# Second product of the first half of each transform step into SBUF, its two additions on GpSimd instead of VectorE

## The chip, the cores and the metric

One Trainium2 chip, one core. The time is the device time of the whole kernel in microseconds (us), the median of three executions: 278.72 us (277.25 to 278.85). A separate execution was profiled; all rows below come from it.

## The reference, cut to what matters

The input x has 4 sequences (batches) of 512 tokens and 128 channels. The kernel computes

```
h = layernorm(x) * (1 + ca) + sa          # ca, sa, ga, ...: from a small modulation product
x = x + ga * attn(h)                      # a Hyena layer, below
h = layernorm(x) * (1 + cb) + sb
x = x + gb * ffn(h)                       # mixture of 32 experts, top 6, and a shared one

attn:  res = conv3(h @ w_in.T + b_in)     # 3 groups of 128 channels: two gates x0, x1 and v
       for n in range(2):
           y = irfft(rfft(v, 1024) * rfft(h_filter[n], 1024))[:512]
           v = y * x_n
       return v.T @ w_out.T + b_out
```

All of it is float32. The change lies in the product of two spectra, `rfft(v) * rfft(h_filter[n])`, a complex product per frequency.

## The kernel before, in words

TensorE forms each transform as a product with a cosine and a sine table. Tables and data are split in a high and a low half of fewer bits, and three products (lines 1123 to 1125) stand for one.

The two long convolutions are worked off in four **steps** s = 0 to 3: convolution s // 2 of two batches at a time. In each step frequencies come in two **halves** kt = 0 and 1 of 128 each (so a step has two halves, and there are eight in all). A half runs like this:

- TensorE: `forward` writes the odd part to PSUM bank 5 (kt = 0) or 3 (kt = 1) and the even part to bank 4 or 2.
- ScalarE: `copy_odd` (line 602) copies the odd part to SBUF.
- VectorE: `fold` (lines 873, 874) forms even minus odd and even plus odd in the two banks. `multiply_spectra` multiplies the two banks, 128x1024, by the filter's `filt_c` into `y` in SBUF (line 904) and by `filt_s` back into the banks (line 907). `add_products` adds the crossed quarters of the second product to `y` (subtraction in line 914, addition in 915, 128x512 each) and raises the semaphore `y_done`.
- GpSimd (POOL in the rows): once `y_done` is high enough it forms sum and difference of the two sides of `y` (`even_odd`, lines 491 and 492), and after ScalarE has rounded each to `y_hi` (line 636) it forms the low halves `y_lo` (line 496). In the slots that CHUNKS_AT names it also splits a chunk of expert weights (`w_lo`, line 466, after ScalarE's `w_hi`, line 595).
- TensorE: `back` transforms `y_hi` and `y_lo` back, after both halves of the step.
- VectorE: `gate` (line 921) multiplies by the gate into v. For the next step TensorE turns v to tokens (line 1229), ScalarE rounds it to `tok_hi` (line 607) and VectorE forms `tok_lo` (line 892, `split_tokens`), which the next `forward` needs.

The projections that make v and the gates (`project`, and `outer_taps` in lines 863 and 865 on VectorE) are put between the steps.

Every engine works through one list written out by hand, in order, and waits on semaphores; there is no planner. Three orders matter here. GpSimd splits weight chunks 0 and 1 before it touches step 0. ScalarE does `y_hi` of half (0, 0) before `project` of the first two gates; in steps 2 and 3 it does `y_hi` of the previous step's remaining work, (1, 0) or (2, 0), before `tok_hi` of the coming step. VectorE in step 3 does the half (3, 0), then `gate`, a fold, the residual sum, the statistics (line 783) and Newton steps (lines 792 to 802) of the second layer norm, `xhat` (line 837), and only then the half (3, 1).

Besides `add_products`, `y_done` releases TensorE: `step_forward` may overwrite the banks of (s - 1, kt) once `y_done` is at least NK*(s - 1) + kt + 1 (NK = 2), and `attention_out(1)`, `logits(0)` and the first `gate_up` wait on it as well.

After the steps come the routing of the experts on VectorE (lines 949 to 991, one line of it the tensor_scalar 989) and four batches of 17 expert units each.

Of the kernel before, what the change touches and what calls it, by code (L numbers as in the profile page):

```python
# [31 lines left out]
ALU = mybir.AluOpType  # L32
# [3 lines left out]
P = 128  # L36
# [3 lines left out]
NK = NJ // 2  # L40
LH = L // 2
HB = B // 2
HW = HB * D
# [40 lines left out]
def build(nc, io, out):  # L84
    ctx = ExitStack()
    with ctx:
        def sem(name):
            return ctx.enter_context(nc.semaphore(name))

        def sb(name, shape, dt=F32):  # L90
            return ctx.enter_context(nc.sbuf_tensor(name, shape, dt))

        def overlay(region, *groups):

            got, most = {}, 0
            for group in groups:
                with ExitStack() as inner:
                    words = 0
                    for name, shape, dt in group:
# [57 lines left out]
        bias_col = sb("bias_col", [P, NT])  # L157
        rstd = sb("rstd", [P, NT])
        newton = sb("newton", [P, NT])
        c_t = sb("c_t", [P, B])  # L160
        silu_c = sb("silu_c", [P, B])
        sign = sb("sign", [P, B])
# [33 lines left out]
        filt_c, filt_s, pair_weights = filt["filt_c"], filt["filt_s"], filt["pair_weights"]  # L196
# [5 lines left out]
        y, even_odd, raw = small["y"], small["even_odd"], small["raw"]  # L202
# [34 lines left out]
        v_t, tok_hi_done, tok_lo_done, odd_mm, even_mm, odd_copied, folded_done, prod_done = (  # L237
            sem(n) for n in ("v_t", "tok_hi_done", "tok_lo_done", "odd_mm", "even_mm", "odd_copied", "folded_done",
                             "prod_done"))
        y_done, even_odd_done, y_hi_done, y_lo_done, inv_mm = (  # L240
            sem(n) for n in ("y_done", "even_odd_done", "y_hi_done", "y_lo_done", "inv_mm"))
# [76 lines left out]
        def slot(s, kt):  # L318

            return (NK * s + kt) % SLOTS  # L320
# [83 lines left out]
        def _(pool):  # L404
            gp = nc.gpsimd
# [51 lines left out]
            def split_weights(q):  # L457

                a, z = chunk_units(q)
                pool.wait_ge(w_hi_done, q + 1)  # L460
                over = z * 3 * D - (NU * 3 * D - SETUP_WORDS)
                if over > 0:
                    pool.wait_ge(even_mm, NK)
                if over > 2 * NJ * ORDER * D:
                    pool.wait_ge(proj_mm, GROUPS * B)
                gp.tensor_tensor(w_lo[:, a:z], w_stage[:, q % 2, 0:z - a], w_hi[:, a:z].bitcast(F32),  # L466
                                 ALU.subtract).then_inc(w_lo_done, 1)

            def split_h2(b):

                pool.wait_ge(h2_hi_done, b + 1)
                gp.tensor_tensor(h2_lo[:, b], h2[:, b], h2_hi[:, b].bitcast(F32),
                                 ALU.subtract).then_inc(h2_lo_done, 1)

            def routing_tables():

                pool.wait_ge(even_mm, NK * (STEPS + 1))
                link(gp.memset(group_max[:], BIG))
                link(gp.memset(masked[:, :, 0:E], 0.0))
                gp.memset(masked[:, :, E:E + 2], BIG).then_inc(tables_done, 1)  # L480
# [3 lines left out]
            for s in range(STEPS):  # L484
                for kt in range(NK):
                    q = NK * s + kt

                    pool.wait_ge(y_done, q + 1)
                    if q:
                        pool.wait_ge(y_lo_done, 2 * q)  # L490
                    gp.tensor_tensor(even_odd[:, 0], y[:, kt, 0], y[:, kt, 1], ALU.add).then_inc(even_odd_done, 1)  # L491
                    gp.tensor_tensor(even_odd[:, 1], y[:, kt, 0], y[:, kt, 1], ALU.subtract).then_inc(even_odd_done, 1)
                    for par in range(2):
                        pool.wait_ge(even_odd_done, 2 * q + par + 1)
                        pool.wait_ge(y_hi_done, 2 * q + par + 1)
                        gp.tensor_tensor(y_lo[:, slot(s, kt), par], even_odd[:, par],  # L496
                                         y_hi[:, slot(s, kt), par].bitcast(F32), ALU.subtract).then_inc(y_lo_done, 1)
                    for c in CHUNKS_AT.get((s, kt), ()):
                        split_weights(c)
                    if (s, kt) == (STEPS - 2, NK - 1):  # L500
                        routing_tables()
                    if (s, kt) == (STEPS - 1, 0):
                        split_h2(0)
# [267 lines left out]
        def _(dve):  # L771
            ve = nc.vector
# [95 lines left out]
            def fold(q, first_bank):  # L868

                folded = banks[:, first_bank:first_bank + 2]  # L870
                dve.wait_ge(even_mm, q + 1)
                dve.wait_ge(odd_copied, q + 1)
                ve.tensor_tensor(folded[:, 1], folded[:, 0], odd[:], ALU.subtract).then_inc(folded_done, 1)
                ve.tensor_tensor(folded[:, 0], folded[:, 0], odd[:], ALU.add).then_inc(folded_done, 1)
                dve.wait_ge(folded_done, 2 * q + 2)
# [19 lines left out]
            def multiply_spectra(s, kt, last_gate=None):  # L895

                n, q = s // 2, NK * s + kt
                folded = banks[:, STEP_EVEN[kt]:STEP_EVEN[kt] + 2]
                shape = [P, 2, 2 * HB, D]
                tiles = lambda a: a.rearrange("p i (r d) -> p i r d", d=D)  # L900
                f = lambda a: a[:, n, 2 * kt:2 * kt + 2].unsqueeze(2).to_broadcast(shape)
                if s:
                    dve.wait_ge(even_odd_done, 2 * (q - NK) + 2)
                ve.tensor_tensor(tiles(y[:, kt]), tiles(folded), f(filt_c), ALU.mult)  # L904
                if last_gate is not None:
                    gate(s - 1, last_gate)
                ve.tensor_tensor(tiles(folded), tiles(folded), f(filt_s), ALU.mult).then_inc(prod_done, 1)  # L907

            def add_products(s, kt):

                dve.wait_ge(prod_done, NK * s + kt + 1)
                quarter = lambda a: a.rearrange("p side (i c) -> p (side i) c", i=2)
                dst, src = quarter(y[:, kt]), quarter(banks[:, STEP_EVEN[kt]:STEP_EVEN[kt] + 2])
                ve.tensor_tensor(dst[:, 0:4:3], dst[:, 0:4:3], src[:, 1:3], ALU.subtract)
                ve.tensor_tensor(dst[:, 1:3], dst[:, 1:3], src[:, 0:4:3], ALU.add).then_inc(y_done, 1)  # L915

            def gate(s, b):

                by_parity = lambda a: a.rearrange("p (m par) -> p par m", par=2)
                dve.wait_ge(inv_mm, HB * s + b % HB + 1)  # L920
                ve.tensor_tensor(by_parity(v[:, b]), bank[6 + b % 2][:].rearrange("p (par m) -> p par m", par=2),  # L921
                                 by_parity(gates[:, s // 2, b]), ALU.mult).then_inc(v_done, 1)
# [34 lines left out]
            def route_groups(b):  # L957

                at = slice(b * NJ, (b + 1) * NJ)
                _, _, kept = route_tables(b)  # L960
                for t in range(b * NJ, (b + 1) * NJ):
                    last = ve.match_replace(kept[:, t - b * NJ], top8[:, t], group_max[:, t], -BIG)
                link(last)
                link(ve.tensor_scalar(group_in[:, at], kept[:, :, 0:N_GROUP], -BIG, None, ALU.is_equal))

            def route_masked(b):

                at = slice(b * NJ, (b + 1) * NJ)
                _, bias, _ = route_tables(b)
                grouped = lambda a: a.rearrange("p t (g s) -> p t g s", g=N_GROUP)  # L970
                chosen = group_in[:, at].bitcast(U32).unsqueeze(3).to_broadcast([P, NJ, N_GROUP, GS])
                link(ve.copy_predicated(grouped(masked[:, at, 0:E]), chosen, grouped(bias)))
# [21 lines left out]

            def fold_step(s, kt):

                if NK * s + kt:
                    dve.wait_ge(y_done, NK * s + kt)
                fold(NK + NK * s + kt, STEP_EVEN[kt])

            for m in range(HB):
# [5 lines left out]
            fold(1, FILTER_EVEN[1])  # L1007
            rotate(1)
            fold_step(0, 0)
            dve.wait_ge(filt_done, 2 * NK)  # L1010

            LAST = STEPS - 1
            for s in range(LAST):
# [22 lines left out]
                if 1 <= s:  # L1036
                    for m in step_projections(s + 1):
                        outer_taps(m)

            fold_step(LAST, 0)  # L1040
            multiply_spectra(LAST, 0)
            gate(LAST - 1, 0)
            add_products(LAST, 0)
            fold_step(LAST, 1)
            residual(0)
# [3 lines left out]
            gate(LAST - 1, 1)  # L1049
            multiply_spectra(LAST, 1)  # L1050
            add_products(LAST, 1)
            dve.wait_ge(tables_done, 1)
            for route in (route_maxima, route_groups, route_masked, route_experts, route_weights):
# [411 lines left out]
```

## Time and profile before

| | us | what it is |
|---|---|---|
| median of 3 executions | 278.72 | 277.25 to 278.85 |
| profiled execution, its time | 280.42 | 1.70 above the median |
| profiled execution, its span | 278.6 | first to last instruction; 1.8 lie around it |
| TensorE busy | 251.2 | 90% of the span |
| VectorE busy | 214.7 | 77% |
| GpSimd busy | 172.6 | 62% |
| ScalarE busy | 151.5 | 54% |

The granted clock of TensorE is 1.00 in every stretch. The steps fill the stretch from about 36 to 110 us; the experts run from there to the end. In a row of the timeline the bracket at the end tells how long the engine stood idle before the instruction and who released it.

### The profile page before, as it was taken

What the parts mean: (1) busy time and instruction counts of PE and PEld (TensorE: products, weight loads), DVE (VectorE), ACT (ScalarE), POOL (GpSimd) and SP (SyncE); (2) the same over time, 40 slices, a digit from 0 to 9 for tenths busy, and PEclk for the clock granted to TensorE, in tenths of its full rate; (3) what the DMA queues carried; (4) which work ended last, traced back from release to release, by engine and by line L of the source; (5) the groups of instructions that cost most, each with busy time, mean ns of one, the idle gap of its engine ahead of it and who ended that gap; (6) DMA issues with size and microseconds to landing.
All of it is one profiled execution on the core that took longest, in us unless ns stands there. A gap on an engine that the chain in (4) does not pass through costs nothing.

```text
span 278.6 us, 4449 instructions
## 1 busy us (share of the span) xinstructions
PE 251.2 (90%) x1305; PEld 204.3 (73%) x1305; DVE 214.7 (77%) x497; ACT 151.5 (54%) x286; POOL 172.6 (62%) x149
## 2 busy tenths in 40 slices
PE   1798798988999997978999989999979999999993
PEld 0776785785979975967787768786758888888871
DVE  0899799899999799796799579999377665666650
ACT  2289665765457125049984655544464554655450
POOL 1335977995978937084788745554555656655661
PEclk9999999999999999999999999999999999999999
DMA  4897003112020200298341254541398543348501
GB/s 151 199 410 289 0 1 68 47 56 58 2 56 2 58 0 0 69 184 157 103 95 40 87 152 114 144 119 49 83 159 165 153 132 114 94 131 144 121 0 38
DMA packets 18066, 28.17 MB, mean 101 GB/s; under 512 B 3193, under 2 KB 7934, under 8 KB 17534
## 3 DMA queue, kind: packets, MB, share of 16 engines
q1 hardware_dynamic: 17470, 23.74, 34.5%
q0 software_dynamic: 576, 4.19, 4.0%
q8 instruction: 9, 0.15, 0.2%
q14 instruction: 11, 0.09, 0.1%
HBM read 26.62 MB, written 1.31 MB: 100 GB/s over the span
## 4 chain that ended last, share of the span: by engine, by line
DVE 28%; POOL 25%; issue 22%; PE 12%; ACT 8%; DMA 2%; POOLq 1%; SPq 1%; DVEq 0%
POOL act_lo L516 23%; PE bank L1123 3%; PE bank L1125 3%; PE bank L1124 3%; DVE stats L783 2%; DVE y L904 2%; DMA x<-in_x 2%; DVE bank L907 2%; DVE act L1088 2%; ACT xhat L676 1%; DVE gates L863 1%; ACT v L584 1%; POOL w_lo L466 1%; DVE act L1092 1%; DVE v L921 1%
## 5 line engine op out<-in xcount | busy, mean ns | idle before, releaser
L516 POOL TENSOR_TENSOR act_lo<-act,act_hi 128x512 fp32r<-128x512 f32 x68 | 87.9, 1295 | 56.8 <-ACT act_hi L718 56.4
L1088 DVE TENSOR_TENSOR act<-bank,pair_weights 128x512 f32<-128x512 f32 x62 | 42.8, 690 | 30.4 <-PE bank L1125 22.0
L1123 PE MATMUL bank<-tok_hi,w_lo 128*128 128x512 f32 (+1 forms) x136 | 55.3, 407 | 3.3 <-DVE y L915 1.7
L729 ACT ACTIVATE bank<-bank 128x512 f32<-128x512 f32 x62 | 36.1, 582 | 39.5 <-PE bank L1125 39.3
L718 ACT ACTIVATE act_hi<-act 128x512 fp32r<-128x512 f32 x68 | 42.5, 625 | 26.4 <-DVE act L1092 25.2
L1125 PE MATMUL bank<-tok_hi,w_hi 128*128 128x512 f32 (+1 forms) x136 | 53.6, 394 | 0.0
L1124 PE MATMUL bank<-tok_lo,w_hi 128*128 128x512 f32 (+1 forms) x136 | 53.6, 394 | 0.0
L1092 DVE TENSOR_TENSOR act<-bank,act 128x512 f32<-128x512 f32 x62 | 42.9, 692 | 5.9 <-ACT bank L729 1.9
L1123 PEld LDWEIGHTS bank<-tok_hi,w_lo 128*128 128x128 f32 x136 | 25.6, 188 | 10.1 <-DVE act L1092 2.8
L1123 PE MATMUL bank<-act_hi,w_lo 128*128 128x512 f32 x68 | 27.8, 409 | 4.0 <-ACT moe_t L723 2.5
L1125 PEld LDWEIGHTS bank<-tok_hi,w_hi 128*128 128x128 f32 x136 | 25.6, 188 | 6.1
L1124 PEld LDWEIGHTS bank<-tok_lo,w_hi 128*128 128x128 f32 x136 | 25.6, 188 | 5.2
L1125 PE MATMUL bank<-act_hi,w_hi 128*128 128x512 f32 x68 | 26.8, 395 | 0.0
L1124 PE MATMUL bank<-act_lo,w_hi 128*128 128x512 f32 x68 | 26.6, 391 | 0.0
L636 ACT ACTIVATE y_hi<-even_odd 128x512 fp32r<-128x512 f32 x16 | 10.1, 633 | 22.6 <-POOL even_odd L491 18.0
L1123 PE MATMUL bank<-tok_hi,fwd_lo 128*128 128x256 f32 x64 | 18.6, 291 | 2.1 <-DVE tok_lo L892 1.5
L496 POOL TENSOR_TENSOR y_lo<-even_odd,y_hi 128x512 fp32r<-128x512 f32 x16 | 20.3, 1294 | 0.0
L1123 PEld LDWEIGHTS bank<-act_hi,w_lo 128*128 128x128 f32 x68 | 12.8, 188 | 9.6 <-POOL act_lo L516 3.9
L1123 PE MATMUL bank<-inv_hi,y_lo 128*128 128x256 f32 x64 | 18.7, 293 | 0.1
L1124 PE MATMUL bank<-inv_lo,y_hi 128*128 128x256 f32 x64 | 18.1, 283 | 0.0
L1125 PE MATMUL bank<-inv_hi,y_hi 128*128 128x256 f32 x64 | 18.1, 282 | 0.0
L466 POOL TENSOR_TENSOR w_lo<-w_stage,w_hi 128x768 fp32r<-128x768 f32 (+1 forms) x9 | 15.9, 1777 | 3.5 <-ACT w_hi L595 3.5
(171 smaller groups left out, 518.7 us busy)
## 6 DMA issues: line engine op xcount, KB each, us to landing
pair_weights<-comb_rows SPq DMA_DIRECT2D x128, 128.0 KB, 3.2
w_stage<-in_w_experts SPq DMA_DIRECT2D x8, 384.0 KB, 3.2
x<-in_x SPq DMA_DIRECT2D x4, 256.0 KB, 5.8
fwd_hi<-in_fwd_hi POOLq DMA_DIRECT2D x1, 1024.0 KB, 5.3
fwd_lo<-in_fwd_lo POOLq DMA_DIRECT2D x1, 1024.0 KB, 7.9
inv_hi<-in_inv_hi POOLq DMA_DIRECT2D x1, 1024.0 KB, 9.8
inv_lo<-in_inv_lo POOLq DMA_DIRECT2D x1, 1024.0 KB, 12.2
out<-x SPq DMA_DIRECT2D x4, 256.0 KB, 2.5
```

What stands on the lines that cost most here:

```text
L466: gp.tensor_tensor(w_lo[:, a:z], w_stage[:, q % 2, 0:z - a], w_hi[:, a:z].bitcast(F32), ALU.subtract).then_inc(w_lo_done, 1)
L496: gp.tensor_tensor(y_lo[:, slot(s, kt), par], even_odd[:, par], y_hi[:, slot(s, kt), par].bitcast(F32), ALU.subtract).then_inc(y_lo_done, 1)
L516: gp.tensor_tensor(act_lo[:, half_slot(u)], act[:, u % USLOTS], act_hi[:, half_slot(u)].bitcast(F32), ALU.subtract).then_inc(act_lo_done, 1)
L636: sc.activation(y_hi[:, slot(s, kt), par], even_odd[:, par], ACT.Copy).then_inc(y_hi_done, 1)
L718: sc.activation(act_hi[:, half_slot(u)], act[:, u % USLOTS], ACT.Copy).then_inc(act_hi_done, 1)
L729: sc.activation(gate[:] if u < PAIRS else silu_shared[:], gate[:], ACT.Silu).then_inc(silu_done, 1)
L783: last = ve.bn_stats(stats[:, t], x_tiles[:, t])
L1088: ve.tensor_tensor(act[:, u % USLOTS], bank[UP_BANKS[u % USLOTS]][:], pair_weights[:, u % WSLOTS], ALU.mult).then_inc(gated_done, 1)
L1092: ve.tensor_tensor(act[:, u % USLOTS], bank[GATE_BANKS[u % USLOTS]][:], act[:, u % USLOTS], ALU.mult).then_inc(act_done, 1)
L1123: te.matmul(dst, sl, mh, start=start, stop=False)
L1124: te.matmul(dst, sh, ml, start=False, stop=False)
L1125: return te.matmul(dst, sh, mh, start=False, stop=stop)
```

## The change

The second product of half kt = 0 goes to a new SBUF buffer `cross` and no longer back to PSUM. `add_products` does nothing for kt = 0; GpSimd does both sums instead, in front of its `even_odd` of that half, and raises `y_done`. VectorE waits for that `y_done` before the sums of kt = 1, so that the count stays in order. The half kt = 1 is as before.

```diff
+        cross = sb("cross", [P, 2, 2 * HW])
...
                 for kt in range(NK):
                     q = NK * s + kt
 
+                    if kt == 0:
+                        pool.wait_ge(prod_done, q + 1)
+                        quarter = lambda a: a.rearrange("p side (i c) -> p (side i) c", i=2)
+                        dst, src = quarter(y[:, 0]), quarter(cross[:])
+                        gp.tensor_tensor(dst[:, 0:4:3], dst[:, 0:4:3], src[:, 1:3], ALU.subtract)
+                        gp.tensor_tensor(dst[:, 1:3], dst[:, 1:3], src[:, 0:4:3], ALU.add).then_inc(y_done, 1)
                     pool.wait_ge(y_done, q + 1)
...
                 if last_gate is not None:
                     gate(s - 1, last_gate)
-                ve.tensor_tensor(tiles(folded), tiles(folded), f(filt_s), ALU.mult).then_inc(prod_done, 1)
+                if kt == 0 and s:
+                    dve.wait_ge(y_done, NK * (s - 1) + 1)
+                second = tiles(cross[:]) if kt == 0 else tiles(folded)
+                ve.tensor_tensor(second, tiles(folded), f(filt_s), ALU.mult).then_inc(prod_done, 1)
 
             def add_products(s, kt):
 
+                if kt == 0:
+                    return
+                dve.wait_ge(y_done, NK * s + 1)
                 dve.wait_ge(prod_done, NK * s + kt + 1)
...
             def fold_step(s, kt):
 
-                if NK * s + kt:
-                    dve.wait_ge(y_done, NK * s + kt)
+                if kt and s:
+                    dve.wait_ge(y_done, NK * s)
+                elif s:
+                    dve.wait_ge(prod_done, NK * (s - 1) + 1)
                 fold(NK + NK * s + kt, STEP_EVEN[kt])
```

## Rows read from the trace of the kernel before

**Rows 1.** The page, busy time, share of the span and instructions of each engine.
```profile
PE 251.2 (90%) x1305; PEld 204.3 (73%) x1305; DVE 214.7 (77%) x497; ACT 151.5 (54%) x286; POOL 172.6 (62%) x149
```

**Rows 2.** Chain of waits, 39 to 52 us: start, length, engine, tile, line.
```profile
39.17 0.87 PE bank L1181 x2
40.06 2.41 ACT v L584 x6
42.48 0.74 ACT w_hi L595
43.29 3.63 POOL w_lo L466 x2
46.92 1.25 POOL even_odd L491
48.17 1.26 POOL even_odd L492
...
49.99 1.25 ACT gates L584 x3
...
51.27 0.76 DVE gates L863
```

**Rows 3.** Groups by line and shape; last two DVE rows from 55 to 130 us.
```profile
L491 POOL TENSOR_TENSOR even_odd<-y 128x512 f32<-128x512 f32 x8 | 10.3, 1290 | 7.7 <-DVE y L915 7.5
...
L454 POOL TENSOR_TENSOR x<-x,ga 128x512 f32<-128x512 f32 x4 | 5.0, 1285 | 0.1
...
L907 DVE TENSOR_TENSOR bank<-bank,filt_s 128x1024 f32<-128x1024 f32 x6 | 7.3, 1223 | 0.0
L904 DVE TENSOR_TENSOR y<-bank,filt_c 128x1024 f32<-128x1024 f32 x6 | 7.3, 1220 | 0.1
...
L914 DVE TENSOR_TENSOR y<-y,bank 128x512 f32<-128x512 f32 x6 | 4.1, 682 | 0.1
```

**Rows 4.** Timeline of GpSimd: start, length, line, tile, count, idle before and releaser.
```profile
57.02 1.88 POOL L466 TENSOR_TENSOR w_lo<-w_stage,w_hi 128x768 fp32r<-128x768 f32 x1
59.24 1.29 POOL L491 TENSOR_TENSOR even_odd<-y 128x512 f32<-128x512 f32 x1 [0.34 <-DVE y L915]
...
74.30 1.86 POOL L466 TENSOR_TENSOR w_lo<-w_stage,w_hi 128x768 fp32r<-128x768 f32 x1
77.11 1.29 POOL L491 TENSOR_TENSOR even_odd<-y 128x512 f32<-128x512 f32 x1 [0.95 <-DVE y L915]
...
96.54 2.56 POOL L496 TENSOR_TENSOR y_lo<-even_odd,y_hi 128x512 fp32r<-128x512 f32 x2
```

**Rows 5.** Timeline of ScalarE, steps 1 to 3.
```profile
62.34 0.83 ACT L595 ACTIVATE w_hi<-w_stage 128x768 fp32r<-128x768 f32 x1
64.82 0.60 ACT L607 ACTIVATE tok_hi<-bank 128x512 fp32r<-128x512 f32 x1 [1.65 <-PE bank L1229]
...
80.32 0.60 ACT L607 ACTIVATE tok_hi<-bank 128x512 fp32r<-128x512 f32 x1
```

**Rows 6.** Timeline of VectorE, steps 1 to 3.
```profile
56.62 1.22 DVE L907 TENSOR_TENSOR bank<-bank,filt_s 128x1024 f32<-128x1024 f32 x1
...
59.08 0.74 DVE L863 SCALAR_TENSOR_TENSOR gates<-bank,cols,gates 128x511 f32<-128x511 f32 x1
...
66.75 1.28 DVE L892 TENSOR_TENSOR tok_lo<-bank,tok_hi 128x512 fp32r<-128x512 f32 x2
...
81.87 1.28 DVE L892 TENSOR_TENSOR tok_lo<-bank,tok_hi 128x512 fp32r<-128x512 f32 x2
...
92.07 0.69 DVE L921 TENSOR_TENSOR v<-bank,gates 128x512 f32<-128x512 f32 x1 [1.23 <-PE bank L1125]
...
100.15 1.12 DVE L837 TENSOR_SCALAR xhat<-x,mv,rstd 128x128 f32<-128x128 f32 x4
```

**Rows 7.** VectorE's line 989 and its successor, timeline of the routing.
```profile
109.68 0.93 DVE L989 TENSOR_SCALAR weight_sum<-weight_sum 128x4 f32<-128x4 f32 x1
110.64 0.18 DVE L990 RECIPROCAL weight_sum<-weight_sum 128x4 f32<-128x4 f32 x1
```

**Rows 8.** GpSimd's timeline in the same stretch.
```profile
108.04 2.54 POOL L496 TENSOR_TENSOR y_lo<-even_odd,y_hi 128x512 fp32r<-128x512 f32 x2
```

**Rows 9.** Line 989 in the whole span: min/median/max in ns.
```profile
L989 DVE TENSOR_SCALAR weight_sum<-weight_sum x4: 171/868/925, 109.7 to 189.8; 128x4 f32<-128x4 f32 x4
```

## The prediction

> **What bounds the kernel now.** I read the engines' busy times first, then the chain of waits through the steps, then the timelines of GpSimd, ScalarE and VectorE beside each other. VectorE is busy 77% and GpSimd 62% [rows 1], so over the whole span GpSimd looks like the engine with room. The chain says otherwise for the place that counts. From 39 to 52 us it runs TensorE, ScalarE, **GpSimd**, ScalarE, VectorE: the weight chunks 0 and 1 end at 46.92, both `even_odd` of half (0, 0) follow at once, ScalarE rounds them, and because its list has `y_hi` of (0, 0) ahead of the first gate projection, that projection starts at 49.99 and VectorE's taps at 51.27 [rows 2]. Later the chain runs mostly over VectorE, with GpSimd close behind: it stood idle only 0.34 us before (1, 0) and 0.95 us before (2, 0) [rows 4]. So the reader should see that VectorE is the tighter engine from 51 to about 90 us, but that GpSimd hands to ScalarE, whose ordered list hands to VectorE.
>
> **What is removed.** Four pairs of additions on VectorE, eight instructions of 682 ns [rows 3], 5.5 us of busy time. In time the pair is worth less, as they overlap: from line 907 to line 863 is 59.08 - 56.62 = 2.46 us [rows 6]. Without the pair I take 1.17, near one multiply; so the pair gives VectorE **1.29 us** per step.
>
> **What is added.** Eight instructions of GpSimd on 128x512. Its nearest rows are `even_odd` with 1290 ns and the in-place sum of line 454, through a broadcast view, with 1285 [rows 3]. As two starts lie 1.25 apart [rows 2], a pair with the semaphore round behind it is P = 1.25 + 1.29 + 0.07 = **2.61 us**. Bounds: 2.50 (two starts, nothing else) and 2.75 (two full instructions, 0.1 of waits each). The product into `cross` costs nothing: line 904, which already goes to SBUF, takes 1220 ns beside 1223 of line 907 into PSUM [rows 3]; between gain and loss I allow 0.05 us either way.
>
> **Step 0: +2.61.** GpSimd comes to the sums of (0, 0) at 46.92, when the products have long been there, as its list has both weight chunks first [rows 2]. `even_odd`, `y_hi`, the first gate projection and the taps all move by P: taps at 53.88. The 1.29 that VectorE saves in this step lies ahead of a wait for ScalarE, so it gives nothing. TensorE's next forward transform also waits for this `y_done` and starts near 49.5; it ends its even part before the taps are over, so that costs nothing. VectorE's new wait before the sums of (0, 1) ends at 49.4 and is covered by the same later wait for ScalarE.
>
> **Step 1: +1.29, then +1.87.** Line 907 of (1, 0) moves by 2.61, what follows by only 2.61 - 1.29 = 1.32, call it 1.3. GpSimd has no such relief: its chunk at 57.02 ends at 58.90 + 2.61 = 61.51, then come the sums until 64.1, so `even_odd` of (1, 0) moves from 59.24 to 64.11, +4.87 [rows 4]. ScalarE has `y_hi` of (1, 0) and the chunk's `w_hi` ahead of `tok_hi` for step 2. `w_hi` goes from 62.34 to 67.21, and with 0.83 of it `tok_hi` can't start before 67.97, although TensorE's turned tokens are there at 66.1; before it had waited 1.65 us for them and started at 64.82 [rows 5]. It ends at 68.57, and `tok_lo` starts at 68.62 instead of 66.75: **+1.87** [rows 6]. The cover of 3 us is gone, and GpSimd's lateness passes through ScalarE to VectorE. In terms of P this is 2P - 3.35.
>
> **Step 2: +2.6.** The sums of (1, 1) and all behind them move by 1.87, so the chunk at 74.30 ends at 78.0. The sums of (2, 0) follow until 80.6: `even_odd` from 77.11 to 80.61, +3.5, as the 0.95 of idle time is used up [rows 4]. Before, `tok_hi` for step 3 started at 80.32 right behind `y_hi`; now at 83.82 [rows 5]. `tok_lo` starts at 84.47, not 81.87: **+2.60**, or 3P - 5.2 [rows 6]. So an error of 0.1 in P comes back threefold.
>
> **Step 3: +2.6 kept.** After (3, 0) VectorE waited 1.23 us for TensorE's back transforms before the gate at 92.07 [rows 6]; TensorE is 2.6 late, so the saved 1.29 only lengthens that wait.
>
> **A second effect in step 3.** GpSimd is late by another P there: `y_lo` of (3, 0) ran from 96.54 to 99.10 [rows 4] and will run from about 101.75 to 104.3. VectorE's `xhat` of line 837, four tensor_scalars from SBUF to SBUF, stood at 100.15, when GpSimd was idle [rows 6]; it comes at 102.75, in the middle of `y_lo`. What that does is seen in another place: line 989, a tensor_scalar of 4 columns from SBUF to SBUF, took 0.93 us where its neighbour of the same size took 0.18, and ended at 110.61, just after GpSimd's `y_lo`, which ended at 110.58 [rows 7, 8]; its quickest took 171 ns [rows 9]. So it stood until GpSimd's instruction was over. Line 837 has two per-partition scalars and 128 columns, and no row shows it beside GpSimd: its cost lies between 0 and 104.3 - 102.75 = 1.55 us. I take **1.2**: the first of the four slips in between the two `y_lo`, the others wait for the second one's end.
>
> The Trainium skill, "SBUF — State Buffer", section "Who interferes with whom", has the rule: VectorE and GpSimd share a pair of ports, an exclusive lock held for an instruction, and a tensor_scalar can take it. By that rule line 837 waits and the sum is 2.6 + 1.2; without it the sum would be 2.6. Line 989 agrees with it.
>
> **Sum.** 2.6 + 1.2 = +3.8 us. The stretch behind (second half, routing, weight rows, experts) hangs on VectorE's chain and moves as a whole; I cost it at nothing. On the profiled execution that is 280.42 + 3.8 = 284.2; it stood 1.70 above the median, so against the median 278.72 + 3.8 = **282.5 us**.
>
> **Rivals.**
> 1. *The lock doesn't touch line 837.* Line 837 is wider than line 989 and takes pointer operands, which speaks for it; against it, that both are tensor_scalars within SBUF. Then +2.6: 281.3 us, with the bounds of P 2.3 to 3.0.
> 2. *ScalarE's order absorbs it.* My third chain through ScalarE may be overdrawn: if `tok_hi` of step 3 is bound by TensorE after all, only VectorE's position after step 1, +1.3 to +1.9, remains: about 280.4. For it speaks that these coincidences are within half a microsecond; against, that I read them from rows of three engines.
> 3. *Faster.* VectorE is the bound of the steps and GpSimd's lateness is hidden. Then three pairs of 1.29 count: -3.9, 274.8 us. This decides if GpSimd reached (0, 0) before 44.3 instead of 46.92; rows 2 have it in the chain itself at that place, so little speaks for it.
> 4. *GpSimd's sums are slower than the rows* (strided quarters of 256 in place): at 1.6 us each P is 3.2, and 3P - 5.2 = 4.4, with the lock 5.6: 284.3 us.
>
> **Numbers.** Chances: forecast 0.47, rival 1 0.22, rival 2 0.14, rival 4 0.11, rival 3 0.06. The range takes in rivals 1, 2 in its upper part, and 4, so 279.9 to 284.8. A measurement of this kernel can tell about 1% (2.8 us) from no change. Forecast and rival 4 lie above that, but the forecast only by 1.0 us, so I give a tenth of it away; rival 1 sits just below and gives a third: 0.42 + 0.07 + 0.11 = 0.60 slower, 0.34 within 1%, 0.06 faster.
>
> **What would show it.** In the changed kernel's timeline of GpSimd the first sum should start at 46.9 and `even_odd` of (0, 0) near 49.5; VectorE's first gate taps near 53.9; `tok_lo` 1.9 later in step 2 and 2.6 later in step 3; line 837 in four pieces over about 2.3 us instead of 1.12. The prediction is wrong if the sums take far from 1.29 us, if `tok_hi` in steps 2 and 3 still waits for TensorE, or if line 837 runs 1.12 us beside a busy GpSimd.

## The result, and the profile after

The changed kernel takes 282.12 us in the median of four executions (281.12 to 283.57), beside 278.79 for the kernel before (four executions as well, one more than in the median of 278.72 that the forecast started from). The ratio is **1.0132, 95% interval 1.0089 to 1.0175**, so +3.7 us with +2.5 to +4.9. Forecast were +3.8 and 282.5 us.

The page first. Columns as in [rows 1]:

```profile
PE 254.0 (90%) x1305; PEld 207.2 (74%) x1305; DVE 210.7 (75%) x489; ACT 150.6 (54%) x286; POOL 182.6 (65%) x157
```

VectorE does eight instructions less and 4.0 us less, GpSimd eight more and 10.0 us more. Eight instructions of 682 ns [rows 3] would be 5.5 us, but in a row they start 0.60 apart and overlap, so about 4.8 is what the busy time can lose; about 1 us comes back in one place (line 844, below). In e5, the run without that place, VectorE's busy time is 209.8, 4.9 less than before.

Single executions start 1 to 2 us apart in the loads at the beginning. So I compare traces from a fixed point, the start of weight chunk 0 on GpSimd: 43.29 us before [rows 2], 41.83 after. A row of the changed kernel that reads 1.46 less than one of before is in the same place.

GpSimd's timeline of the changed kernel (start, length, line, tile, count, idle before and releaser); 493 and 494 are the new sums, 498 and 499 `even_odd`, 503 `y_lo`, 467 the weight chunks:

```profile
41.83 3.63 POOL L467 TENSOR_TENSOR w_lo<-w_stage,w_hi 128x768 fp32r<-128x768 f32 x2 [3.51 <-ACT w_hi L602]
45.43 1.26 POOL L493 TENSOR_TENSOR y<-y,cross 128x512 f32<-128x512 f32 x1
46.65 1.26 POOL L494 TENSOR_TENSOR y<-y,cross 128x512 f32<-128x512 f32 x1
47.99 1.29 POOL L498 TENSOR_TENSOR even_odd<-y 128x512 f32<-128x512 f32 x1
...
59.96 1.30 POOL L493 TENSOR_TENSOR y<-y,cross 128x512 f32<-128x512 f32 x1
61.21 1.29 POOL L494 TENSOR_TENSOR y<-y,cross 128x512 f32<-128x512 f32 x1
62.59 1.29 POOL L498 TENSOR_TENSOR even_odd<-y 128x512 f32<-128x512 f32 x1
...
76.44 1.31 POOL L493 TENSOR_TENSOR y<-y,cross 128x512 f32<-128x512 f32 x1
77.69 1.33 POOL L494 TENSOR_TENSOR y<-y,cross 128x512 f32<-128x512 f32 x1
79.09 1.30 POOL L498 TENSOR_TENSOR even_odd<-y 128x512 f32<-128x512 f32 x1
...
100.11 2.53 POOL L503 TENSOR_TENSOR y_lo<-even_odd,y_hi 128x512 fp32r<-128x512 f32 x2
```

The sums stand where they were forecast, right behind the chunks, with no idle time before any of these rows but the first. From the first sum to `even_odd` it is 2.56, 2.63 and 2.65 us in steps 0, 1 and 2: P, forecast as 2.61. `even_odd` of (1, 0) is 20.76 us behind the fixed point instead of 59.24 - 43.29 = 15.95 [rows 4], +4.81 (forecast +4.87).

VectorE's timeline of the changed kernel; 870 are the gate taps, 899 is `tok_lo`, 934 the gate and 844 `xhat`:

```profile
52.36 0.75 DVE L870 SCALAR_TENSOR_TENSOR gates<-bank,cols,gates 128x511 f32<-128x511 f32 x1 [3.13 <-ACT gates L591]
...
67.05 1.29 DVE L899 TENSOR_TENSOR tok_lo<-bank,tok_hi 128x512 fp32r<-128x512 f32 x2 [0.44 <-ACT tok_hi L614]
...
82.82 1.29 DVE L899 TENSOR_TENSOR tok_lo<-bank,tok_hi 128x512 fp32r<-128x512 f32 x2 [0.85 <-ACT tok_hi L614]
...
93.03 0.69 DVE L934 TENSOR_TENSOR v<-bank,gates 128x512 f32<-128x512 f32 x1 [1.26 <-PE bank L1140]
...
101.12 2.11 DVE L844 TENSOR_SCALAR xhat<-x,mv,rstd 128x128 f32<-128x128 f32 x4
103.15 0.68 DVE L934 TENSOR_TENSOR v<-bank,gates 128x512 f32<-128x512 f32 x1
```

The brackets ahead of both `tok_lo` are new and the one ahead of the taps has grown, as it was 0.81 in the kernel before:

```profile
51.27 0.75 DVE L863 SCALAR_TENSOR_TENSOR gates<-bank,cols,gates 128x511 f32<-128x511 f32 x1 [0.81 <-ACT gates L584]
```

So three waits for ScalarE stand where VectorE is handed work. The wait for TensorE ahead of the gate is as it was (1.23 in [rows 6]). Behind the fixed point the rows are late by 2.55 (taps, against [rows 2]), 1.76 and 2.41 (`tok_lo` of steps 2 and 3), 2.42 (gate) and 2.43 (`xhat`, against [rows 6]), and the gate behind `xhat` (103.15) by 3.43, as `xhat` takes 2.11 us instead of 1.12.

ScalarE's timeline ahead of step 2 in the changed kernel shows how lateness is handed on:

```profile
63.91 0.63 ACT L643 ACTIVATE y_hi<-even_odd 128x512 fp32r<-128x512 f32 x1 [4.04 <-POOL even_odd L498]
65.17 0.63 ACT L643 ACTIVATE y_hi<-even_odd 128x512 fp32r<-128x512 f32 x1 [0.62 <-POOL even_odd L499]
65.70 0.83 ACT L602 ACTIVATE w_hi<-w_stage 128x768 fp32r<-128x768 f32 x1
66.44 1.06 ACT L614 ACTIVATE tok_hi<-bank 128x512 fp32r<-128x512 f32 x2
```

ScalarE stands 4.04 us for GpSimd and then has both `tok_hi` in one piece with no wait: TensorE's tokens lay ready. In [rows 5] it waited 1.65 us for those tokens.

### The profile page after: what moved, and what is told of

Same layout as the page of the kernel before. It is cut to its first block, busy times and chain, and to the rows that moved or that the text cites. A ratio compares the mean times of both kernels' runs of the same rounds, so it can differ in the third digit from the quotient of the medians.

```text
span 281.3 us, 4453 instructions
## 1 busy us (share of the span) xinstructions
PE 254.0 (90%) x1305; PEld 207.2 (74%) x1305; DVE 210.7 (75%) x489; ACT 150.6 (54%) x286; POOL 182.6 (65%) x157
## 3 DMA queue, kind: packets, MB, share of 16 engines
HBM read 26.62 MB, written 1.31 MB: 99 GB/s over the span
## 4 chain that ended last, share of the span: by engine, by line
POOL 34%; issue 23%; DVE 18%; PE 13%; ACT 8%; DMA 1%; POOLq 1%; SPq 1%; DVEq 0%
POOL act_lo L523 23%; PE bank L1138 4%; PE bank L1139 4%; PE bank L1140 4%; POOL even_odd L498 2%; POOL y_lo L503 2%; DVE stats L790 2%; POOL w_lo L467 2%; POOL even_odd L499 2%; ACT xhat L683 1%; POOL y L493 1%; POOL y L494 1%; ACT v L591 1%; DVE tok_lo L899 1%; DVE act L1103 1%
## 5 line engine op out<-in xcount | busy, mean ns | idle before, releaser
L1138 PE MATMUL bank<-tok_hi,w_lo 128*128 128x512 f32 (+1 forms) x136 | 56.1, 412 | 3.6 <-DVE act L1107 1.8
L1138 PE MATMUL bank<-tok_hi,fwd_lo 128*128 128x256 f32 x64 | 19.2, 300 | 5.4 <-DVE tok_lo L899 2.7
L1138 PEld LDWEIGHTS bank<-tok_hi,fwd_lo 128*128 128x128 f32 x64 | 12.8, 200 | 8.2 <-DVE tok_lo L899 4.6
L1140 PE MATMUL bank<-tok_hi,fwd_hi 128*128 128x256 f32 x64 | 18.8, 293 | 0.0
L1139 PE MATMUL bank<-tok_lo,fwd_hi 128*128 128x256 f32 x64 | 18.7, 292 | 0.0
```

Of the source, the lines that this page charges most:

```text
L1138: te.matmul(dst, sl, mh, start=start, stop=False)
L1139: te.matmul(dst, sh, ml, start=False, stop=False)
L1140: return te.matmul(dst, sh, mh, start=False, stop=stop)
```

## The experiments

Two theories stood before the first of these runs. The **order theory**: a pair of sums costs what GpSimd's place in the lists makes of it, through ScalarE's list to VectorE, with a separate 1 us in step 3 where line 844 meets GpSimd. The **even price**: each of the four pairs costs about 0.9 us. The table has all runs. The columns after the interval are us behind the fixed point (start of chunk 0) less the same for the kernel before: `even_odd` of (0, 0), first `tok_lo` of steps 2 and 3, the gate before `xhat`, then the length of `xhat` itself and the end of routing (`comb`, from start to start).

| kernel | ratio, 95% interval | even_odd 0 | tok_lo 2 | tok_lo 3 | gate | xhat takes | comb |
|---|---|---|---|---|---|---|---|
| changed | 1.0132 (1.0089 to 1.0175) | +2.58 | +1.76 | +2.41 | +2.42 | 2.11 | +3.47 |
| e1 step 0 only | 1.0077 (1.0040 to 1.0114) | +2.59 | +2.58 | +2.57 | +2.59 | 1.11 | +2.60 |
| e2 steps 1 to 3 | 1.0033 (0.9997 to 1.0069) | 0.02 | -0.82 | -0.22 | -0.20 | 2.12 | +0.87 |
| e3 sums first | 1.0037 (1.0003 to 1.0072) | 0.01 | -0.82 | -0.22 | -0.20 | 2.12 | +0.88 |
| e4 TensorE by product | 1.0127 (1.0045 to 1.0209) | +2.64 | +1.79 | +2.41 | +2.43 | 2.12 | +3.52 |
| e5 y_lo behind xhat | 1.0108 (1.0070 to 1.0145) | +2.57 | +1.75 | +2.37 | +2.39 | 1.11 | +2.43 |
| e6 step 3 only | 1.0019 (0.9989 to 1.0049) | 0.02 | 0.01 | 0.00 | +0.01 | 2.12 | +1.09 |
| e7 in turn | 1.0132 (1.0102 to 1.0163) | +2.60 | +1.24 | +1.12 | +1.71 | 2.12 | +2.80 |
| e8 steps 1, 2, in turn | 0.9979 (0.9952 to 1.0005) | -0.01 | -1.31 | -1.41 | -0.82 | 1.11 | -0.86 |
| e9 step 1, in turn | 0.9955 (0.9923 to 0.9986) | 0.02 | -1.32 | -1.34 | -1.33 | 1.12 | -1.37 |
| e10 steps 1, 2, tokens first | 0.9971 (0.9943 to 1.0000) | 0.01 | -1.31 | -1.61 | -1.59 | 1.11 | -1.62 |
| e11 steps 1, 2 | 0.9981 (0.9953 to 1.0010) | 0.00 | -0.81 | -0.19 | -0.17 | 1.12 | -0.17 |

Positions agree between executions within a few hundredths where kernels do the same, so the table tells kernels apart that the whole time can't.

### Which steps pay

e1, e2, e6 and e11 let GpSimd form the sums in some steps only; the others are as in the kernel before. The edit, with a tuple of the steps in question (VectorE's waits on `y_done` follow the same tuple and are left out here):

```diff
-                    if kt == 0:
+                    if kt == 0 and s in POOL_STEPS:
                         pool.wait_ge(prod_done, q + 1)
...
-                second = tiles(cross[:]) if kt == 0 else tiles(folded)
+                second = tiles(cross[:]) if kt == 0 and s in POOL_STEPS else tiles(folded)
...
-                if kt == 0:
+                if kt == 0 and s in POOL_STEPS:
                     return
```

**e1, POOL_STEPS = (0,)**

> GpSimd forms the sums of the first half in step 0 alone; in steps 1 to 3 VectorE does, as before. Order theory (GpSimd comes late to half (0,0), ScalarE's list hands that on): the whole pair of 2.6 us is paid in step 0 and nothing gives it back, first gate taps +2.6 against the kernel before, about +2.6 us in all. Rival (every pair costs the same, about 3.7 / 4 us, by slower instructions or a contention beside VectorE): +0.9 us.

Measured 1.0077, +2.1 us (+1.1 to +3.2). The even price (+0.9) is outside. GpSimd's timeline of e1:

```profile
42.47 3.65 POOL L468 TENSOR_TENSOR w_lo<-w_stage,w_hi 128x768 fp32r<-128x768 f32 x2 [3.51 <-ACT w_hi L603]
46.07 1.26 POOL L494 TENSOR_TENSOR y<-y,cross 128x512 f32<-128x512 f32 x1
```

VectorE's timeline of e1:

```profile
53.02 0.75 DVE L871 SCALAR_TENSOR_TENSOR gates<-bank,cols,gates 128x511 f32<-128x511 f32 x1 [3.14 <-ACT gates L592]
```

The sums stand behind the chunks as in the changed kernel, VectorE stands 3.14 us for ScalarE, and 2.57 to 2.60 are carried unchanged to the end of routing: one pair, the full price, nothing given back.

**e2, POOL_STEPS = (1, 2, 3)**

> Step 0 as before, GpSimd forms the sums in steps 1 to 3. Order theory: tok_lo of step 2 0.7 us earlier than before, tok_lo of step 3 level with before, then +1.0 us as line 837 (xhat) meets GpSimd's y_lo: about +1.0 us in all. Rival (every pair costs the same): +2.8 us.

Measured 1.0033, +0.9 us (-0.1 to +1.9); +2.8 is outside. Three pairs cost a quarter of what all four do. The positions, -0.82, -0.22 and then a long `xhat`, are the expected ones.

**e6, POOL_STEPS = (3,)**

> GpSimd forms the sums in step 3 alone. Port theory: nothing is late before line 837, but GpSimd's y_lo of (3,0) moves by 2.6 us into it, line 837 takes 2.1 us instead of 1.1: +1.0 us. Rival (only lateness of the earlier steps costs): 0.

Measured 1.0019, +0.5 us (-0.3 to +1.4): the time alone decides nothing between 0 and 1.0. The rows do. Nothing is late before line 845, yet it is long. VectorE's timeline of e6:

```profile
99.71 2.12 DVE L845 TENSOR_SCALAR xhat<-x,mv,rstd 128x128 f32<-128x128 f32 x4
```

GpSimd's timeline of e6:

```profile
98.69 2.54 POOL L504 TENSOR_TENSOR y_lo<-even_odd,y_hi 128x512 fp32r<-128x512 f32 x2
```

`y_lo` ran until 101.23 and `xhat` began at 99.71.

**e11, POOL_STEPS = (1, 2)**

> GpSimd forms the sums in steps 1 and 2, ScalarE's list as in the kernel before. Order theory: VectorE wins 1.3 us in step 1 and ScalarE's list takes 0.5 of it back; step 2 takes the rest back: tok_lo of step 3 level with before (-0.2), line 837 not lengthened: -0.2 us. Rival (each pair costs the same): +1.9 us.

Measured 0.9981, -0.5 us (-1.3 to +0.3), so the even price (+1.9) is outside and -0.2 inside; the positions are -0.81, -0.19, -0.17. VectorE's two saved pairs are worth 2.6 us and the gain is 0.2. ScalarE's list takes 0.5 of the rest in step 1 and 0.9 in step 2. The other 1.1 goes to TensorE: in every run with the sums of step 2 on GpSimd the last gate ahead of `tok_lo` of step 3 waits 0.99 us for TensorE's back transforms, and in no other. The row of the changed kernel, on VectorE:

```profile
80.14 0.69 DVE L934 TENSOR_TENSOR v<-bank,gates 128x512 f32<-128x512 f32 x1 [0.99 <-PE bank L1140]
```

### Step 0: is it GpSimd's order, or TensorE's release?

**e3**: as the changed kernel, with the sums of (0, 0) ahead of the two chunks.

```diff
+            sums(0)
             for q in range(EARLY_CHUNKS):
                 split_weights(q)
...
-                    if kt == 0:
+                    if kt == 0 and s:
+                        sums(q)
```

> As the changed kernel, but GpSimd forms the sums of half (0,0) ahead of weight chunks 0 and 1, where it stood idle for 3.5 us. Order theory: step 0 costs nothing, the rest as with sums in steps 1 to 3, +1.0 us against before. Rival (every pair costs the same): +3.7 us, as the changed kernel.

Measured 1.0037, +1.0 us (+0.1 to +2.0). GpSimd of e3:

```profile
38.30 1.28 POOL L488 TENSOR_TENSOR y<-y,cross 128x512 f32<-128x512 f32 x1
39.52 1.31 POOL L489 TENSOR_TENSOR y<-y,cross 128x512 f32<-128x512 f32 x1
41.84 3.64 POOL L467 TENSOR_TENSOR w_lo<-w_stage,w_hi 128x768 fp32r<-128x768 f32 x2 [1.01 <-ACT w_hi L607]
45.43 1.30 POOL L503 TENSOR_TENSOR even_odd<-y 128x512 f32<-128x512 f32 x1
```

The same two instructions as in the changed kernel, of the same length, now cost nothing: they fill 2.5 of the 3.51 us in which GpSimd waits for ScalarE. All positions are those of e2. So the price of step 0 is the place in the list.

**e4**: as the changed kernel, but TensorE's release is another.

```diff
-                        pe.wait_ge(y_done, NK * (s - 1) + kt + 1)
+                        pe.wait_ge(y_done if kt else prod_done, NK * (s - 1) + kt + 1)
```

> As the changed kernel, but TensorE may overwrite the banks of a first half as soon as the second product has read them, and no longer waits for GpSimd's sums. Order theory: TensorE starts its transform of step 1 2.5 us earlier and only waits longer behind it; ScalarE's order still holds the gate taps back: same as the changed kernel, +3.7 us, within 0.5. Rival (TensorE's late release in step 0 is what costs): 1.5 to 2.5 us less than the changed kernel.

Measured 1.0127, the time of the changed kernel. Its interval, +1.3 to +5.8 us, holds most of the rival's range too, so the rows decide: all positions are within 0.06 us of the changed kernel's, although TensorE starts its transform of step 1 2.59 us earlier, 3.63 behind the fixed point instead of 6.22. TensorE's row of e4:

```profile
45.68 0.39 PE L1138 MATMUL bank<-tok_hi,fwd_lo 128*128 128x256 f32 x1
```

TensorE's late start in step 1 (its row stands in the last section) is real, and it is free.

### Step 3: line 844 beside GpSimd

**e5**: as the changed kernel, with one wait ahead of `y_lo` of (3, 0).

```diff
+                    if q == NK * (STEPS - 1):
+                        pool.wait_ge(xhat_done, HB + 1)
                     for par in range(2):
                         pool.wait_ge(even_odd_done, 2 * q + par + 1)
```

> As the changed kernel, but in step 3 GpSimd forms y_lo of half (3,0) only after line 837 (xhat) is done, so that the two never overlap. Port theory: line 837's four pieces take 1.1 us again instead of 2.1, and the time is 1.0 us below the changed kernel, +2.7 against before. Rival (the pieces are slow for another reason, such as two operands late in SBUF, or that time is hidden): no change, +3.7.

Measured 1.0108, +3.0 us (+2.0 to +4.0), and the changed kernel's interval overlaps, so again the rows must tell. VectorE's timeline of e5:

```profile
100.65 1.11 DVE L846 TENSOR_SCALAR xhat<-x,mv,rstd 128x128 f32<-128x128 f32 x4
101.68 0.69 DVE L936 TENSOR_TENSOR v<-bank,gates 128x512 f32<-128x512 f32 x1
```

GpSimd's timeline of e5:

```profile
101.84 2.52 POOL L505 TENSOR_TENSOR y_lo<-even_odd,y_hi 128x512 fp32r<-128x512 f32 x2 [2.13 <-DVE xhat L846]
```

A wait more on GpSimd makes VectorE's four instructions 1.0 us shorter, and `comb` comes 1.04 us earlier than in the changed kernel. The single instructions, min/median/max in ns, of the changed kernel:

```profile
L844 DVE TENSOR_SCALAR xhat<-x,mv,rstd x12: 334/341/1319, 16.3 to 102.9; 128x128 f32<-128x128 f32 x12
```

and of e5:

```profile
L846 DVE TENSOR_SCALAR xhat<-x,mv,rstd x12: 339/341/347, 15.8 to 101.4; 128x128 f32<-128x128 f32 x12
```

The median stays at 341 and the longest is 1319 instead of 347. Which one it is, and what it stood for, single rows of the changed kernel show, two of VectorE and GpSimd's second `y_lo`:

```profile
101.12 0.36 DVE L844 TENSOR_SCALAR xhat<-x,mv,rstd 128x128 f32<-128x128 f32 x1
101.40 1.32 DVE L844 TENSOR_SCALAR xhat<-x,mv,rstd 128x128 f32<-128x128 f32 x1
101.36 1.28 POOL L503 TENSOR_TENSOR y_lo<-even_odd,y_hi 128x512 fp32r<-128x512 f32 x1
```

The first of the four pieces took 0.36 us, although it began 0.24 before the second `y_lo`, with the first still under way. The second piece began 0.04 behind the second `y_lo` and ended at 102.72, 0.08 behind its end; the other two followed at their usual pace. So one piece alone pays, and the four lose 1.0 us and not the whole overlap.

### ScalarE's list

**e7**: as the changed kernel, ScalarE with `y_hi` and `tok_hi` in turn ahead of steps 2 and 3. **e8**: the same list, sums on GpSimd in steps 1 and 2. **e9**: sums in step 1 only, the new list ahead of step 2 only. **e10**: sums in steps 1 and 2, in turn ahead of step 2, both `tok_hi` before both `y_hi` ahead of step 3. The edit of e7 (`spectrum_half` forms one of the two `y_hi` of a half):

```diff
                 if s >= 2:
-                    for b in step_batches(s):
+                    for par, b in enumerate(step_batches(s)):
+                        spectrum_half(NK * (s - 1), par)
                         split_tokens(s, b)
+                    for c in CHUNKS_AT.get((s - 1, 0), ()):
+                        split_weights(c)
...
-                if s:
+                if s == STEPS - 1:
                     spectra_and_weights(s, 0)
```

> As the changed kernel, but in steps 2 and 3 ScalarE's list has y_hi and tok_hi in turn (one y_hi, tok_hi of the first batch, the other y_hi, tok_hi of the second, then the weight chunk). Order theory (GpSimd's lateness reaches VectorE through ScalarE's list): against the kernel before tok_lo of step 2 +1.3 us instead of +1.8, tok_lo of step 3 +1.6 instead of +2.4, in the end about 0.8 to 1.1 us below the changed kernel, +2.7 against before. Rival (GpSimd is late for TensorE's back transforms directly): no change, +3.7.

e7 is a partial miss: 1.0132 (+2.8 to +4.5 us), not the forecast +2.7. That is the time that its rival names, no change. The positions do move (the gate +1.71, not +2.42, and `comb` 0.67 us earlier than in the changed kernel). At `tok_lo` of step 3 the first piece is at +1.12, but the second comes apart from it. VectorE of e7, and the second piece in the kernel before:

```profile
81.94 0.69 DVE L910 TENSOR_TENSOR tok_lo<-bank,tok_hi 128x512 fp32r<-128x512 f32 x1
83.12 0.69 DVE L910 TENSOR_TENSOR tok_lo<-bank,tok_hi 128x512 fp32r<-128x512 f32 x1 [0.49 <-ACT tok_hi L614]
...
82.47 0.68 DVE L892 TENSOR_TENSOR tok_lo<-bank,tok_hi 128x512 fp32r<-128x512 f32 x1
```

The second piece is at 40.88 behind the fixed point instead of 39.18, +1.70, close to the forecast +1.6, and the gate follows it. A first piece that is early is worth nothing, as one matmul of TensorE takes both batches. So the list carries 0.7 us of the lateness by the trace, and the whole times don't show even that.

> GpSimd forms the sums in steps 1 and 2 alone, and ScalarE has y_hi and tok_hi in turn as in the run before. Order theory: step 0 costs nothing, the lock in step 3 is not met, VectorE keeps 1.3 us of the first pair and TensorE's chain limits the second: tok_lo of step 3 about 1.0 us earlier than before, -1.0 us (-0.4%). Rival (GpSimd's sums never pay): 0 or above.

0.9979, -0.6 us (-1.3 to +0.1): the sign is not settled by the time, which holds -1.0 and 0; the positions end at -0.86.

> GpSimd forms the sums in step 1 alone; ScalarE has y_hi and tok_hi in turn ahead of step 2 and is as before ahead of step 3. Order theory: VectorE is 1.3 us ahead from step 1 on and nothing takes it back, as GpSimd's 0.95 us of idle time ahead of half (2,0) stays and ScalarE's list ahead of step 3 keeps its place: both pieces of tok_lo of steps 2 and 3 and the gate behind them 1.3 us earlier than before, -1.3 us (-0.5%). Rival (TensorE or GpSimd gives nothing back; sums on GpSimd never pay): 0.

**e9 beats both kernels**: 0.9955 (0.9923 to 0.9986), -1.3 us, median 277.63. Its shifts are -1.32, -1.34, -1.33 and -1.37: one saved pair of additions, kept to the end. ScalarE of e9 ahead of step 2:

```profile
62.03 0.63 ACT L658 ACTIVATE y_hi<-even_odd 128x512 fp32r<-128x512 f32 x1 [4.04 <-POOL even_odd L499]
62.69 0.60 ACT L615 ACTIVATE tok_hi<-bank 128x512 fp32r<-128x512 f32 x1
63.27 0.63 ACT L658 ACTIVATE y_hi<-even_odd 128x512 fp32r<-128x512 f32 x1
64.41 0.60 ACT L615 ACTIVATE tok_hi<-bank 128x512 fp32r<-128x512 f32 x1 [0.51 <-PE bank L1259]
```

The second `tok_hi` waits for TensorE again, and not for GpSimd. No run has the new list without the sums; that it would give nothing by itself ahead of step 2 is argued from [rows 5], where the old list already waits 1.65 us for TensorE, and not shown.

> GpSimd forms the sums in steps 1 and 2; ahead of step 2 ScalarE has y_hi and tok_hi in turn, ahead of step 3 both tok_hi before both y_hi. Order theory: -1.3 us after step 1, another 0.2 to 0.3 us in step 2 before TensorE's back transforms bound the gate: about -1.5 us (-0.5%), if the later y_hi doesn't hold up GpSimd's half (2,1). Rival (GpSimd is then late for the back transforms of step 2): the gate behind step 2 is no earlier than with both in turn, -0.8 us.

0.9971 (0.9943 to 1.0000), -0.8 us. The positions (-1.59 at the gate) are the forecast -1.5, the time is the rival's -0.8, and its interval holds both. By its positions it is 0.2 us ahead of e9, by its times not; the two can't be told apart. Even without ScalarE's list in the way, the second pair gives 0.3 us and not 1.3: the 0.99 of waiting for TensorE stands in e10 too.

## Why the prediction was right

**Price of a pair, P = 2.61.** Measured 2.56, 2.63 and 2.65. In step 0 each sum took 1.26 us, in the others 1.28 to 1.33: the quarters in a stride cost nothing extra, which refutes rival 4. (The upper bound of 2.75 is 2.78 by its own terms, 2 x 1.29 + 2 x 0.1; nothing hangs on it.)

**Step 0, +2.61.** Measured +2.58 at `even_odd`, +2.55 at the taps. Shown by e1 (the whole price from this step alone) and e3 (none of it with another order). That TensorE's late release costs nothing is shown by e4.

**Step 1, +1.3, then +1.87.** Measured +1.76. Shown by the wait of [rows 5] that is gone, and by e7, where another order gives +1.24.

**Step 2, +2.60.** Measured +2.41, the largest miss of the steps, in three small parts: `even_odd` of (2, 0) came at +3.44 against +3.5; `tok_hi` in one piece follows `y_hi` after 0.54 us, and I had moved the old 0.62 along; `tok_lo` follows `tok_hi` after 0.61 and not 0.65. The route through ScalarE's list is right, as e7 shows, but a second one was left out: TensorE's back transforms held the last gate before `tok_lo` to +1.46 already. e2 and e11 show the same step without step 0's lateness: from -0.82 to -0.22 and from -0.81 to -0.19, a loss of 0.6 in both; with step 0's lateness it is 0.65.

**Step 3 keeps it.** Measured +2.42. The number is right, the reason in the prediction is not. The saved 1.29 should have lengthened VectorE's wait ahead of the gate, but that wait is 1.26 us and was 1.23 [rows 6]. In VectorE's list the sums of (3, 0) stand behind the gate, so taking them out can't change it. Two rows of the kernel before, the first sum and the residual sum, and the residual sum of the changed kernel:

```profile
92.68 0.68 DVE L914 TENSOR_TENSOR y<-y,bank 128x512 f32<-128x512 f32 x1
95.89 0.69 DVE L928 TENSOR_TENSOR x<-bank,x 128x512 f32<-128x512 f32 x1 [0.61 <-DVE bank L874]
...
96.86 0.69 DVE L941 TENSOR_TENSOR x<-bank,x 128x512 f32<-128x512 f32 x1 [1.93 <-issue]
```

The pair went into the idle time ahead of the residual sum, which has grown by 1.32 us. By the kernel's list that sum waits for TensorE's attention product, which in turn needs the gate, and it starts 3.82 us behind the gate before and 3.83 after. The idle time is 1.93 in every run with the sums of step 3 on GpSimd and 0.61 in every other.

**Line 844, +1.2.** Measured +0.99 in its length. Rival 1 is refuted by e5 and e6. The forecast had the first piece slip in and the others wait for the second `y_lo`'s end; the rows show that in the main, and the estimate was 0.2 too high. The Trainium skill, "SBUF — State Buffer", section "Who interferes with whom", calls the pair of ports that VectorE and GpSimd share an exclusive lock; the second piece, over 0.08 us behind GpSimd's instruction, agrees. That the first piece ran beside the end of the first `y_lo` is not explained by any run. In [rows 7] the same was to be seen at a place that had nothing to do with the change.

**Sum, +3.8.** Measured +3.47 at the end of routing, 0.3 less, as the misses of step 2 and of line 844 have the same sign. The whole time moved by 3.7 with an interval 2.4 us wide, so that it comes within 0.1 of the forecast is in part luck. The trace has 0.7 us more from GpSimd's first weighted activation (`act` times `pair_weights`) to the end (160.87 us instead of 160.14), which I had costed at nothing; over all thirteen traces this stretch lies between 158.69 and 162.11 without regard to what the kernel does in the steps, so a cause of its own isn't shown.

Rivals 2 (ScalarE absorbs it) and 3 (faster) are refuted by the positions of the changed kernel. What decided between the two halves of the price was in no whole time, only in the rows.

## What to carry to other kernels

Work moved to the less busy engine costs what it does at its place in that engine's list, not what its share of busy time says. Find where the receiving engine stands idle with the inputs ready (here 3.5 us ahead of a weight chunk, unused by the change), and follow who waits for what it does next through every ordered list between. An engine's saving is kept only as far as the next wait for someone else: of four saved pairs one gave its 1.3 us (e9), and only with the list of a third engine in another order; a second gave 0.3 more by the positions (e10).

## What was not expected of the hardware

TensorE's granted clock. In the changed kernel TensorE stood still for 2.66 us, for GpSimd's `y_done`. The first matmul behind it and some later ones:

```profile
48.05 0.36 PE L1138 MATMUL bank<-tok_hi,fwd_lo 128*128 128x256 f32 x1 [2.66 <-POOL y L494]
48.25 0.28 PE L1139 MATMUL bank<-tok_lo,fwd_hi 128*128 128x256 f32 x1
48.37 0.28 PE L1140 MATMUL bank<-tok_hi,fwd_hi 128*128 128x256 f32 x1
...
49.65 0.41 PE L1138 MATMUL bank<-tok_hi,fwd_lo 128*128 128x256 f32 x1
...
50.29 0.41 PE L1138 MATMUL bank<-tok_hi,fwd_lo 128*128 128x256 f32 x1
```

The stretch from 48 to 52 us of the changed kernel (busy times of TensorE, its loads, VectorE, ScalarE, GpSimd; granted clock; DMA share, GB/s):

```profile
48.00:52.00 4.00, 3.95 (x23) 3.98 (x24) 1.23 (x2) 2.09 (x5) 4.00 (x4) 0.68 0.05 19
```

and of e1, which has the same pause (2.67 us):

```profile
48.00:52.00 4.00, 3.29 (x28) 3.33 (x29) 1.59 (x3) 1.43 (x4) 3.92 (x4) 1.00 0.18 68
```

In the changed kernel the granted clock is 0.68 in the mean, the lower of its two levels (1.2 of 2.4 GHz) for a part of the stretch, and there a matmul starts every 0.21 us (three in 0.64) and not every 0.12, as right behind the pause. The same dip stands in e7 (0.58). But e1 and e5, with the same pause, keep 1.00. Of the four profiles with the pause two have the dip here, of the nine without it none; so a pause may be a condition and is not enough, and what else it takes the runs don't show. Nor does the lower clock need this pause: five of the thirteen traces have another dip between 100 and 115 us, during the routing (0.74 from 105 to 110 us in the changed kernel, 0.69 in e8, which has no pause at 48 us). The dip behind the pause cost nothing, as ScalarE was later still: all four profiles with the pause have the taps at +2.55 to +2.57. Where TensorE sets the end, a wait of this length might have a second price behind it.
